# Sixth round beside the first FFN, eight slots in a last round, and both selections behind the last search piece

## The chip, the cores and the metric

The kernel runs on one NeuronCore of a Trainium2 chip. The metric is device time in microseconds of one execution; lower is better.

## What is computed

Sixteen sequences of 256 tokens with 128 features (4096 tokens) pass through two layers. Each layer adds `s * g` to its input `x`, where `xn = layernorm(x)`, `s` is an attention output and `g = silu(ffn(xn))`:

```
layer 0: s = attention, 16 heads of 8, one shared key and value head
         g = silu(shared expert (512 wide) + 15 routed experts (256 wide), gates of the top 3 + xn)
         x = x + s * g
layer 1: s = causal attention, 16 heads of 8, of each query row only the 32 largest scores stay
         (top_k, then softmax over them, then values, then the output projection)
         g = silu(8 experts (512 wide), top 2 of each token, each expert's output times its mean weight)
         x = x + s * g
```

All is float32 in the reference.

## The kernel before, in words

The tokens are cut into 8 chunks of 512 (two sequences each). All work is laid out by `plan()` (L127) as a list of *frames*. A frame holds some steps, which are tiles or slots, and at most one *round*. Each engine walks the same list of frames and steps in its own in-order instruction stream, and the streams meet in semaphores alone. So a step's place sets the order on an engine and not a time.

- **F frames** carry a chunk's layer-0 FFN (the "first FFN"): 34 tiles of 128 hidden features (`TILES0`). Per tile TensorE multiplies with three passes (L799 to L801) and multiplies down (L808), ScalarE applies GELU (L1100), and GpSimd multiplies a routed expert's tile with its gate (L1631). The chunk's tiles are split evenly over `FRAMES_F` frames; chunk 0 has one frame without a round, chunk 1 sixteen tiles without one and then `FRAMES_F1` = 4 frames.
- **X frames** carry a chunk's layer-0 attention, 16 pairs of heads in 2 frames: scores (L886), row maxima on VectorE (L1332), transposed scores (L898), exponentials (L1161), values (L936).
- **G frames**, the *last rounds*, come after all chunks. Each has `SLOTS_G` slots. From frame `FFN_FROM` = 6 on, over `FFN_FRAMES` = 26 frames, 97 steps of the layer-1 FFN (23 listed tiles of 512 token rows, 4 steps each, and 5 for the lag) are spread evenly over the slots: gate and up products (L824 to L826), SiLU and copy on ScalarE (L1109, L1110), their product on GpSimd (L1637), down (L838). In the last nine G frames GpSimd gathers the layer-1 FFN output of a chunk with eight indirect DMAs (L1732), adds the two halves (L1739), ScalarE takes the SiLU (L1271), GpSimd multiplies with `sall` and adds to `xall` (L1746, L1748), and SP stores the chunk.

A **round** is one sixth of a sequence's layer-1 attention; there are 16 x 6 = 96, numbered through, in F, X and G frames from chunk 1 on. It has two *thirds*. For both, VectorE does a search in 8 pieces: piece 0 finds each row's 8 largest scores (`MAX8`, L1357) and writes the negated maximum (L1383), piece 1 replaces them by a mark (`MATCH_REPLACE8`, L1364), and pieces 2 to 4 and 5 to 7 find and mark the next 8 three times for the first and the second third. ScalarE takes the exponentials (`exp1`, L1147) after piece 1. The *selection* (L1371) then keeps the exponentials whose score was marked; in X frames GpSimd does it instead (L1756). In the frame after, TensorE *turns* the selected numbers (L907), ScalarE empties the turned bank (L1168), and TensorE multiplies with the values (L922). The scores of the round that follows (L853, L858) are made in the frame before it, after `exp1` has freed the bank. Queries and keys for a later round are projected (`qk1`, L955, L956), copied by ScalarE (L1197, L1202), split by GpSimd (L1769) and *spread* by ScalarE (L1132) `SPREAD_LAG` steps later.

Where a part stands in a frame is a share of its steps, `k = int(share * steps)`: `SCORES_AT` for the next round's scores, `TURN_AT` and `VALUES_AT` for the two thirds of the round before, `EXP_AT` for the exponentials, `QK_AT` for the projections. The `*_TILE` names give the tiles of the F frames at which the chunk's own projections (q0, k0, v0) and the earlier chunk's ending (o0 outputs, standard deviation, norm, router logits, ranks) are done; VectorE does such a part one step later. On TensorE a step comes in this order: the tile or FFN step, the next round's scores, turns, values, shared work. On ScalarE: GELU or X exponentials, `exp1`, the step's SiLU, emptying, outputs, spread, shared work (the projections' copies among it).

VectorE takes as many pieces in a step as this line says, and selects here:

```python
upto = max(done, -(-8 * (k + 1) // n_steps))
...
if n not in by_pool:
    if piece == SELECT_A:
        select(both[0])
    if piece == 7:
        select(both[1])
```

Of the kernel before, what the change touches and what calls it, by code (L numbers as in the profile page):

```python
# [57 lines left out]


F0_TILES = 16  # L60
FRAMES_F1, FRAMES_F, FRAMES_X = 4, 5, 2
SLOTS_G = 5
DOWN_LAG = 3
SPREAD_LAG = 2
FFN_FROM, FFN_FRAMES = 6, 26


SCORES_AT = dict(F=0.6, X=0.6, G=0.45)
TURN_AT = dict(F=(0.0, 0.3), X=(0.0, 0.3), G=(0.0, 0.3))
VALUES_AT = dict(F=(0.5, 0.8), X=(0.6, 0.75), G=(0.5, 0.8))  # L70

EXP_AT = dict(F=0.25, X=0.25, G=0.25)
QK_AT = dict(F=0.3, X=0.3, G=0.3)

V1_AT = (1, 0.15)
O1_AT = ((1, 0.45), (1, 0.9))
ATT1_AT, Y1_AT = (2, 0.1), (3, 0.0)

O0_TILE, STD_TILE, LN_TILE, LOGITS_TILE, RANK_TILE = (1, 3, 5, 7), 8, 10, 12, 15
Q0_TILE, K0_TILE, V0_TILE = (18, 21, 24, 25), 27, 32  # L80

SELECT_A = 6
POOL_SELECTS = "X"

PIECES_X = 5
# [41 lines left out]
def plan():  # L127
    frames, taken = [], 0

    def add(kind, chunk, groups, searched=True):  # L130
        nonlocal taken
        for g, steps in enumerate(groups):
            frames.append(Frame(kind, chunk, steps, taken if searched else None,
                                steps[0] == 0, g == len(groups) - 1))
            taken += searched
# [12 lines left out]
    first_g = len(frames)  # L148
    add("G", NCH, [list(range(SLOTS_G))] * (LAST + 1 - taken))

    def use(fr, k, name):
        fr.uses.setdefault(k, []).append(name)
# [16 lines left out]
    for fr in frames:  # L169
# [3 lines left out]
        for j in range(2, HG * NSEQ):  # L173
            if 3 * j // 2 - 2 == fr.n:
                use(fr, fr.at(QK_AT[fr.kind]), ("qk1", j))
        if r == V1_AT[0]:
            use(fr, fr.at(V1_AT[1]), ("v1", s))
        for q in range(2):
# [12 lines left out]
    n_steps = STEPS1 + DOWN_LAG + 2  # L191
    slot_of = [SLOTS_G * FFN_FROM + q * SLOTS_G * FFN_FRAMES // n_steps for q in range(n_steps)]
    step1 = {(first_g + u // SLOTS_G, u % SLOTS_G): q for q, u in enumerate(slot_of)}
    for j in range(LISTED):
        u = slot_of[PER_E1 * (j - 1) + 1] if j else slot_of[0] - 2
        use(g[u // SLOTS_G], u % SLOTS_G, ("x1", j))
    return frames, first_g, step1


def build(nc, A, out):  # L200
# [5 lines left out]
    with ExitStack() as ctx:  # L206
# [439 lines left out]
        for f, fr in enumerate(frames):  # L646
            if fr.kind == "X" and fr.first:
                uses += [("ffn", fr.chunk), ("m", fr.chunk, 0)]
            for k, u in enumerate(fr.steps):
# [6 lines left out]
                for m in range(2):  # L656
                    if fr.n and k == fr.at(VALUES_AT[fr.kind][m]):
                        outputs_before[1, 2 * fr.n - 2 + m] = n_out
# [79 lines left out]
        with nc.Block(no_gpsimd_drain=True) as blk:  # L738
# [49 lines left out]
            def _(pe):  # L788
# [113 lines left out]
                def turn(n2):  # L902
                    if n2:
                        pe.wait_ge(pts_ready, n2)
                    numerators_ready(pe, n2)
                    for m in range(4):
                        last = nc.tensor.transpose(PT[:, m * P:(m + 1) * P], e1[:, n2 % 3, m * P:(m + 1) * P],  # L907
                                                   ident[:, :])
                    last.then_inc(turned, 1)
# [124 lines left out]
                for f, fr in enumerate(frames):  # L1034
# [16 lines left out]
                    for k, t in enumerate(fr.steps):  # L1051
# [8 lines left out]
                        if (f, k) in step1:  # L1060
# [3 lines left out]
                            if 0 <= n1 - DOWN_LAG < STEPS1:  # L1064
                                down1(n1 - DOWN_LAG)
                        if follows is not None and k == (fr.at(SCORES_AT[fr.kind]) if fr.n is not None else len(fr.steps) - 1):
                            scores1(follows)
                        if fr.n:
                            for m in range(2):
                                if k == fr.at(TURN_AT[fr.kind][m]):  # L1070
                                    turn(2 * fr.n - 2 + m)
# [6 lines left out]
                        for m in range(2):  # L1078
                            if fr.n and k == fr.at(VALUES_AT[fr.kind][m]):
                                values1(2 * fr.n - 2 + m)  # L1080
# [11 lines left out]
            def _(act):  # L1092
# [181 lines left out]
                for f, fr in enumerate(frames):  # L1274
# [11 lines left out]
                    for k, t in enumerate(fr.steps):  # L1286
# [10 lines left out]
                        if fr.n:  # L1297
                            for m in range(2):
                                if k == fr.at(TURN_AT[fr.kind][m]):
                                    empty(2 * fr.n - 2 + m)  # L1300
                        if fr.kind == "X" and t % 2 and t >= 3:
                            output0(c, t // 2 - 1)
                        for m in range(2):
                            if fr.n and k == fr.at(VALUES_AT[fr.kind][m]):
                                output1(2 * fr.n - 2 + m)
                        later = [(name, left - 1) for name, left in later]
                        for name, left in later:
                            if left == 0:
                                spread(name[1])
                        later += [(name, SPREAD_LAG) for name in fr.has(k) if name[0] == "qk1"]  # L1310
                        for name in fr.has(k):
# [15 lines left out]
            def _(dve):  # L1327
# [47 lines left out]
                def search(n, piece):  # L1375
# [18 lines left out]
# [3 lines that stand above are left out]
# [228 lines left out]
            def _(pool):  # L1625
# [146 lines left out]
                for f, fr in enumerate(frames):  # L1772
                    c = fr.chunk
                    for k, t in enumerate(fr.steps):
# [6 lines left out]
                        if fr.kind == "F":  # L1781
# [4 lines left out]
                            if c and 18 <= t < 18 + 2 * CT:  # L1786
                                tail_scatter(c - 1, t - 18)
                        if f == first_g + 3 and k == SLOTS_G - 1:
                            tail_slots(NCH - 1)
                            for n in range(2 * CT):  # L1790
                                tail_scatter(NCH - 1, n)
                        if (f, k) == (first_g + 4, SLOTS_G - 2):
                            for j in range(2):
# [97 lines left out]
```

## Time and profile before

| what | value |
|---|---|
| median of 3 runs | 2064.3 us (2060.77 to 2065.52) |
| the profiled execution's own time | 2059.36 us |
| its span, first to last instruction | 2057.6 us |
| its mean granted TensorE clock | 0.885 of full speed |
| instructions | 37955 |
| busy: TensorE, VectorE, ScalarE, GpSimd | 78%, 72%, 66%, 48% of the span |

The numbers come from one profiled execution. PE is TensorE's matmuls, PEld its weight loads, DVE VectorE, ACT ScalarE, POOL GpSimd, SP the queue of the plain DMAs. L12 is a line of the kernel. PEclk is the granted TensorE clock as a share of full speed. An engine's "idle before" is the time it stood still just ahead of an instruction, and the name behind the arrow is what ended that time. Busy TensorE isn't TensorE at its peak, since the ends of pipelined matmuls are modelled.

### The profile page before, as it was taken

Reading aid. Unit: us, or ns where it says so; the run is one execution under the profiler, and the core shown is the slowest. Engines: PE = TensorE matmul, PEld = TensorE weight load, DVE = VectorE, ACT = ScalarE, POOL = GpSimd, SP = SyncE. Lnnn points to the kernel's source line nnn. Section 1 sums busy time; section 2 is a strip of 40 time slices with the busy share of each in tenths; the row PEclk is TensorE's granted clock in tenths of the full one; section 3 lists DMA queues with packets and bytes.
Section 4 is the critical chain, followed back from the end, with each engine's and each line's share of the span. In section 5 each row is a group of like instructions: output and inputs, shape, how many; then the busy total and the mean of one; then the engine's idle time right before and its main releaser. Section 6 shows DMA issues by size and latency. Waiting matters only on the chain. (4 is left out here: it accounts for less than half of the span.)

```text
span 2057.6 us, 37955 instructions
## 1 busy us (share of the span) xinstructions
PE 1606.8 (78%) x12094; PEld 1166.7 (57%) x12094; DVE 1487.6 (72%) x6699; ACT 1348.4 (66%) x2758; POOL 995.5 (48%) x897
## 2 busy tenths in 40 slices
PE   3799888988888888988988886678887878856243
PEld 3456455555555555555555554467777777744232
DVE  5124878778878768777888858968684867799654
ACT  2456768767767758667668665378886878844342
POOL 2343723723724713722723631357776777512664
PEclk9999999999999989999999998579998999955555
DMA  4232211211212201211211120112222222100111
GB/s 151 63 112 48 81 43 38 83 52 38 91 43 48 87 38 37 73 62 32 67 73 37 48 87 4 35 48 68 78 65 65 63 72 73 37 6 11 42 40 33
DMA packets 42920, 117.03 MB, mean 57 GB/s; under 512 B 7425, under 2 KB 16402, under 8 KB 41938
## 3 DMA queue, kind: packets, MB, share of 16 engines
q1 hardware_dynamic: 27312, 74.87, 11.5%
q0 software_dynamic: 12928, 38.55, 6.0%
q8 instruction: 98, 1.61, 0.3%
q10 hardware_dynamic: 2482, 1.19, 0.2%
q14 instruction: 100, 0.82, 0.1%
HBM read 102.00 MB, written 46.66 MB: 72 GB/s over the span
## 5 line engine op out<-in xcount | busy, mean ns | idle before, releaser
L1631 POOL TENSOR_TENSOR hb<-hb,gate 128x512 f32<-128x512 f32 x240 | 309.1, 1298 | 271.3 <-ACT hb L1100 270.4
L1364 DVE MATCH_REPLACE8 xr<-top,xr 128x96 f32<-128x96 f32 (+6 forms) x1344 | 402.3, 306 | 0.0
L1357 DVE MAX8 top<-xr 128x8 f32<-128x96 f32 (+6 forms) x1344 | 355.6, 310 | 8.2 <-DVE att L1409 7.0
L1332 DVE TENSOR_REDUCE mx<-ps 128x2 f32<-128x512 f32 x256 | 163.8, 686 | 168.9 <-PE ps L886 165.0
L808 PE MATMUL ps<-hb,w 128*128 128x512 f32 x544 | 282.1, 610 | 0.0
L1769 POOL TENSOR_TENSOR q<-full,high 128x256 fp32r<-128x256 f32 x64 | 47.6, 743 | 442.5 <-ACT high L1202 439.0
L907 PE MATMUL ps<-ident,e 128*128 128x128 f32 x768 | 140.7, 314 | 133.7 <-ACT pts L1168 81.2
L1100 ACT ACTIVATE hb<-ps,b 128x512 f32<-128x512 f32 x272 | 183.2, 683 | 92.2 <-PE ps L801 90.7
L1371 DVE SCALAR_TENSOR_TENSOR e<-xr,e 128x448 f32<-128x448 f32 (+1 forms) x164 | 147.6, 900 | 102.0 <-ACT e L1147 99.2
L799 PE MATMUL ps<-xhi,w1hi 128*128 128x512 f32 x272 | 174.5, 641 | 33.9 <-ACT hb L1100 26.5
L907 PEld LDWEIGHTS ps<-ident,e 128*128 128x128 f32 x768 | 104.4, 161 | 156.6 <-ACT pts L1168 90.4
L1147 ACT ACTIVATE e<-ps,nm 128x32 f32<-128x32 f32 (+7 forms) x512 | 150.2, 388 | 21.1 <-DVE xr L1364 20.1
L824 PE MATMUL ps<-w1lo,w1hi 128*128 128x256 f32 x368 | 118.3, 322 | 57.7 <-ACT hb L1110 38.5
L1168 ACT ACTIVATE pts<-ps 128x512 f32<-128x512 f32 x192 | 116.5, 607 | 67.1 <-PE ps L907 66.6
L1357 DVE MAX8 top<-ps 128x8 f32<-128x32 f32 (+7 forms) x512 | 119.3, 297 | 52.6 <-PE ps L858 47.5
L1161 ACT ACTIVATE hb<-ps 128x512 f32<-128x512 f32 x192 | 106.9, 597 | 58.0 <-PE ps L898 56.1
L898 PE MATMUL ps<-q,gate 128*128 128x256 f32 x512 | 114.2, 324 | 29.8 <-DVE mx L1332 25.4
L1364 DVE MATCH_REPLACE8 xr<-top,ps 128x96 f32<-128x96 f32 (+6 forms) x448 | 135.2, 311 | 0.1
L886 PE MATMUL ps<-gate,q 128*128 128x256 f32 x512 | 111.6, 329 | 20.4 <-DVE mx L1332 9.0
L808 PEld LDWEIGHTS ps<-hb,w 128*128 128x128 f32 x544 | 99.1, 195 | 28.9 <-issue 14.4
L1132 ACT ACTIVATE qbd<-q,group 128x256 fp32r<-128x256 f32 x256 | 108.9, 502 | 9.3 <-POOL q L1769 8.9
L858 PE MATMUL ps<-k,qbd 128*128 128x32 f32 (+7 forms) x512 | 113.5, 340 | 0.0
(252 smaller groups left out, 4153.4 us busy)
## 6 DMA issues: line engine op xcount, KB each, us to landing
gate<-gates_t SPq DMA_DIRECT2D x120, 256.0 KB, 3.2
raw<-in_w_dram SPq DMA_DIRECT2D x1, 2176.0 KB, 14.0
w<-in_w_dram SPq DMA_DIRECT2D x1, 2176.0 KB, 17.6
xall<-in_x_dram SPq DMA_DIRECT2D x4, 512.0 KB, 6.9
out_dram<-xall SPq DMA_DIRECT2D x8, 256.0 KB, 2.3
slots_x<-g,idx POOLq DMA_INDIRECT x64
w<-slots_y,slots POOLq DMA_INDIRECT x64
wq<-in_wq_dram ACTq DMA_DIRECT2D x2, 256.0 KB
```

Of the source, the lines that this page charges most:

```text
L799: nc.tensor.matmul(o, w1hi[:, f], xhi[:, :], start=True, stop=False)
L808: nc.tensor.matmul(ACC, w2[:, t, :], hb[:, t % HB, :], start=(t == 0), stop=False).then_inc(down_done, 1)
L824: nc.tensor.matmul(o, w_hi[j % 2][:, w], x1hi[j % 2][:, x], start=True, stop=False)
L907: last = nc.tensor.transpose(PT[:, m * P:(m + 1) * P], e1[:, n2 % 3, m * P:(m + 1) * P], ident[:, :])
L1100: nc.scalar.activation(hb[:, t % HB, :], ps[:, B_H0 + t % 2, :], ACT.Gelu, bias=b1[:, t:t + 1]).then_inc(act_done, 1)
L1147: last = nc.scalar.activation(e1[:, n2 % 3, c0:c0 + w], S1[:, m, c0:c0 + w], ACT.Exp, bias=nm1[:, m, i:i + 1], scale=SCALE)
L1168: nc.scalar.activation(pts[:, n2 % 2, :], PT, ACT.Copy).then_inc(pts_ready, 1)
L1332: nc.vector.reduce_max(mx0[:, u // 2 % 2, :, 32 * g + R_MAX], ps[:, slot_at["M", h] % 3, :].rearrange("p (q k) -> p q k", k=SEQ), AX_X).th ...
L1357: nc.vector.max(top, src).then_inc(top_found, 1)
L1364: nc.vector.match_replace(rest, top, src, TAKEN).then_inc(top_taken, 1)
L1371: nc.vector.scalar_tensor_tensor(out=e, in0=spaced(xr[:, n2 % 3, :], first, step, count, width), scalar=IS_TAKEN, in1=e, op0=ALU.is_lt, op ...
L1631: nc.gpsimd.tensor_tensor(h, h, gate[:, e % 4, :], ALU.mult).then_inc(gated, 1)
```

## The change

Only the plan's numbers change; no function does.

- A chunk's F tiles are split over 6 frames in place of 5 (from chunk 2 on), each with a round, so that 54 rounds instead of 48 stand beside the chunks, and 42 G frames follow instead of 48.
- A G frame has 8 slots in place of 5. The layer-1 FFN stays in G frames 6 to 31, its 97 steps on 208 slots instead of 130.
- The first third is selected behind piece 7 (`SELECT_A`), right ahead of the second, no longer behind piece 6.
- The spread comes 3 steps after its projection instead of 2.
- Shares move. In a G frame, in slots (of 5 before, of 8 after): exponentials 1 to 2, projection 1 to 2, next scores 2 to 3, turns 0 and 1 to 0 and 3, values 2 and 4 to 4 and 6. In an F frame of 6 tiles: turns to 0 and 3, values to 1 and 5, next scores at 3, exponentials at 1. In an X frame of 8 pairs: next scores 4 to 6, projection 2 to 1.
- Some tiles of the chunk's own uses move by one.

```diff
-FRAMES_F1, FRAMES_F, FRAMES_X = 4, 5, 2
-SLOTS_G = 5
+FRAMES_F1, FRAMES_F, FRAMES_X = 4, 6, 2
+SLOTS_G = 8
 DOWN_LAG = 3
-SPREAD_LAG = 2
+SPREAD_LAG = 3
 FFN_FROM, FFN_FRAMES = 6, 26
...
-SCORES_AT = dict(F=0.6, X=0.6, G=0.45)
-TURN_AT = dict(F=(0.0, 0.3), X=(0.0, 0.3), G=(0.0, 0.3))
-VALUES_AT = dict(F=(0.5, 0.8), X=(0.6, 0.75), G=(0.5, 0.8))
+SCORES_AT = dict(F=0.6, X=0.75, G=0.45)
+TURN_AT = dict(F=(0.0, 0.6), X=(0.0, 0.3), G=(0.0, 0.45))
+VALUES_AT = dict(F=(0.3, 0.9), X=(0.6, 0.75), G=(0.5, 0.8))
...
-QK_AT = dict(F=0.3, X=0.3, G=0.3)
-
-V1_AT = (1, 0.15)
+QK_AT = dict(F=0.3, X=0.15, G=0.3)
+
+V1_AT = (1, 0.0)
...
-O0_TILE, STD_TILE, LN_TILE, LOGITS_TILE, RANK_TILE = (1, 3, 5, 7), 8, 10, 12, 15
-Q0_TILE, K0_TILE, V0_TILE = (18, 21, 24, 25), 27, 32
-
-SELECT_A = 6
+O0_TILE, STD_TILE, LN_TILE, LOGITS_TILE, RANK_TILE = (0, 2, 4, 6), 8, 9, 12, 14
+Q0_TILE, K0_TILE, V0_TILE = (18, 20, 22, 25), 27, 31
+
+SELECT_A = 7
```

## Rows read from the trace of the kernel before

**Rows 1.** The page's first part: busy us, share of the span, instructions.
```profile
PE 1606.8 (78%) x12094; PEld 1166.7 (57%) x12094; DVE 1487.6 (72%) x6699; ACT 1348.4 (66%) x2758; POOL 995.5 (48%) x897
```
**Rows 2.** Windows of the last rounds: us, busy (instructions) by engine, clock, DMA.
```profile
core 0: us, PE busy (x) PEld busy (x) DVE busy (x) ACT busy (x) POOL busy (x), PEclk, DMA share, GB/s
1807.20:1888.50 81.30, 49.48 (x435) 37.35 (x435) 79.61 (x426) 38.32 (x99) 11.14 (x15) 0.58 0.01 4
1888.50:2057.60 169.10, 64.11 (x581) 47.36 (x581) 104.45 (x542) 65.44 (x135) 91.50 (x90) 0.53 0.14 37
1347.60:1807.20 459.60, 375.05 (x3546) 343.50 (x3547) 327.75 (x1569) 369.01 (x867) 311.36 (x256) 0.92 0.20 63
```
**Rows 3.** F windows: chunk 0, chunk 6, and sum and mean of chunks 2 to 7.
```profile
70.00:133.80 63.80, 62.58 (x194) 37.16 (x195) 1.12 (x2) 33.44 (x50) 44.10 (x35) 0.95 0.36 120
944.00:1051.20 107.20, 93.89 (x584) 57.84 (x585) 90.28 (x391) 78.43 (x144) 62.89 (x57) 0.97 0.27 82
sum 624.80, PE 558.25 PEld 346.60 DVE 486.19 ACT 453.42 POOL 358.80; mean PE 93.04 PEld 57.77 DVE 81.03 ACT 75.57 POOL 59.80
```
**Rows 4.** Line L1383, the minus-max of a round, in 1807.2 to 1888.5.
```profile
L1383 DVE TENSOR_SCALAR nm<-top x8: 171/172/173, 1807.2 to 1888.5; 128x6 f32<-128x6 f32 x8
```
**Rows 5.** Line L799, first matmul of a tile: ns, first and last start; chunks 0, 1, 7.
```profile
L799 PE MATMUL ps<-xhi,w1hi x34: 390/793/796, 71.2 to 126.5; 128*128 128x512 f32 x34
L799 PE MATMUL ps<-xhi,w1hi x34: 397/580/1057, 174.7 to 265.4; 128*128 128x512 f32 x34
L799 PE MATMUL ps<-xhi,w1hi x34: 397/504/1415, 1100.4 to 1200.8; 128*128 128x512 f32 x34
```
**Rows 6.** Groups in chunk 6's F window, 944.0 to 1051.2: busy, mean ns, idle before.
```profile
L1631 POOL TENSOR_TENSOR hb<-hb,gate 128x512 f32<-128x512 f32 x30 | 38.8, 1305 | 24.5 <-ACT hb L1100 24.4
L1371 DVE SCALAR_TENSOR_TENSOR e<-xr,e 128x448 f32<-128x448 f32 (+1 forms) x10 | 13.0, 1300 | 0.2
L1383 DVE TENSOR_SCALAR nm<-top 128x6 f32<-128x6 f32 x6 | 9.4, 1572 | 0.7
L1407 DVE RECIPROCAL rc<-ps 128x16 f32<-128x16 f32 x6 | 1.5, 253 | 11.4 <-PE ps L943 11.4
```
**Rows 7.** Groups in the free rounds, 1807.2 to 1888.5.
```profile
L1364 DVE MATCH_REPLACE8 xr<-top,xr 128x160 f32<-128x160 f32 (+6 forms) x99 | 29.6, 308 | 0.0
L907 PE MATMUL ps<-ident,e 128*128 128x128 f32 x53 | 14.2, 417 | 22.9 <-DVE e L1371 21.5 <-ACT pts L1168 1.4
L1371 DVE SCALAR_TENSOR_TENSOR e<-xr,e 128x448 f32<-128x448 f32 (+1 forms) x14 | 8.4, 601 | 0.2
L1383 DVE TENSOR_SCALAR nm<-top 128x6 f32<-128x6 f32 x8 | 1.4, 172 | 0.9
```
**Rows 8.** Groups beside the layer-1 FFN, 1347.6 to 1807.2.
```profile
L824 PE MATMUL ps<-w1lo,w1hi 128*128 128x256 f32 x368 | 118.3, 322 | 57.7 <-ACT hb L1110 38.5 <-ACT more L1110 12.1 <-POOL w1lo L1676 6.7
L1371 DVE SCALAR_TENSOR_TENSOR e<-xr,e 128x448 f32<-128x448 f32 (+1 forms) x52 | 47.1, 905 | 35.5 <-ACT e L1147 34.6
```
**Rows 9.** Timeline, 1570 to 1576: start, us, what, idle before.
```profile
1570.71 1.28 ACT L1147 ACT_TABLE_LOAD   x1 [0.18 <-ACT w1lo L1264]
1572.00 1.51 ACT L1147 ACTIVATE e<-ps,nm 128x32 f32<-128x32 f32 x5
...
1573.53 1.28 ACT L1109 ACT_TABLE_LOAD   x1
...
1575.53 0.58 PE L824 MATMUL ps<-w1lo,w1hi 128*128 128x256 f32 x1 [4.36 <-ACT hb L1110]
```
**Rows 10.** Lines L1732 (gathers) and L1702 (row scatters): ns, first and last start.
```profile
L1732 POOL DMA_INDIRECT w<-slots_y,slots x64: 940/945/1446, 1883.2 to 2024.6; - x64
L1702 POOL DMA_INDIRECT slots_y<-mx,row_of x12: 1001/1030/1218, 1386.6 to 1801.6; - x12
```
**Rows 11.** Waits, 1880 to 2057: us in total, times, longest.
```profile
ACT w L1271 <- POOL w L1739: 65.7, 7, 11.6
POOL q L1769 <- ACT high L1202: 42.1, 5, 11.4
```
**Rows 12.** DMA issues: count, median us to landing.
```profile
slots_y<-mx,row_of POOLq DMA_INDIRECT x12, 2.7
```

## The prediction

> **What bounds the kernel now.** Read first the busy shares: no engine is busy throughout, TensorE 78%, VectorE 72%, ScalarE 66% [rows 1]. So the kernel has stages with different limits, and the windows by stage come next. The reader is to see that VectorE is busy 79.6 of 81.3 us in the seven rounds behind the FFN slots, that TensorE is busy 375 and ScalarE 369 of 459.6 us in the 26 rounds beside them while VectorE has 132 us idle, and that no engine is full in the last nine rounds, beside the gathers [rows 2]. Beside a chunk's first FFN (five rounds, six chunks) TensorE is busy 93.0 and VectorE 81.0 of 104.1 us, as means of the six windows [rows 3].
>
> So a round costs VectorE a full slot of time where nothing else is wanted, and beside the first FFN VectorE has a mean of 23 us idle per chunk. The change moves six rounds from the first place to the second.
>
> **The removed end.** The plan has 96 rounds. Before, 6 + 6x7 = 48 stand beside the chunks and 48 are last rounds; after, 6 + 6x8 = 54 and 42. The FFN keeps its 26 frames from frame 6 on, and the gathers keep the last nine. What disappears is six of the seven rounds between them. Seven of them last 81.3 us, from the first to the eighth minus-max at 1807.2 and 1888.5 [rows 4], 11.6 each; six are **-69.7 us**. They issue no DMA. Their shared work (query and key projections, values, outputs) is tied to round numbers and moves with them, and every round number keeps its distance to the end.
>
> **The added rounds beside the first FFN.** Three ways to price one:
> - From TensorE's spans of the first matmul of a tile (34 tiles): 55.3 us with no round (chunk 0), 90.7 with four, and 93.5, 97.1, 95.1, 94.2, 97.3, 100.4 with five, mean 96.3; of the six the last is shown [rows 5]. The fifth round by itself is worth 96.3 - 90.7 = 5.6; the average of five is (96.3 - 55.3)/5 = 8.2, which still holds the earlier chunk's norm and routing.
> - TensorE's busy time: (93.0 - 62.6)/5 = 6.1 a round, 93.0 being the mean of the six windows [rows 3].
> - VectorE's: a free round is 79.6/7 = 11.4 busy. Beside the gate multiplies the minus-max takes 1572 ns against 172, and a selection 1300 against 601 [rows 6, 7]: 1.40 + 2x0.70 = 2.8 more, so 14.2. Busy goes from a mean of 81 to 95, in the worst chunk from 90.3 to 104.5. That fits in a window of 104 + 8 = 112.
>
> I take 8.0, as TensorE is the nearest to full and the sixth round also tightens the order: 6x8.0 = **+48 us**. The bounds are 3 (TensorE takes half of its 6.1 out of its own 11 us of idle time) and 14.2 (VectorE's whole price, its idle time kept). ScalarE's part, two table loads of 1283 ns and five to six exponentials, lies in its own idle time: it is busy 75.6 of these windows [rows 3].
>
> The Trainium skill bears on this term, in its page "SBUF — State Buffer", section "SBUF: two separate sides": VectorE and GpSimd share a port pair as an exclusive lock, and the one that comes second waits for the whole instruction of the other. The trace agrees in kind: the minus-max and the selection are what grows, beside GpSimd multiplies of 1305 ns each [rows 6, 7]. If each of the three met a whole multiply, 3x1305 = 3.9 us would be added in place of 2.8, a round would be 15.3, and the rule makes the pair of selections put back to back the worst place for it; it is the price of the first rival at its upper end, 6x15.3 = 92.
>
> **The FFN slots, five to eight a frame.** The 97 steps stay in 26 frames, 3.7 a frame; only their order against the round's pieces changes. Where does TensorE wait there? At the first matmul of a step, 57.7 us in all, for ScalarE's copy of the step before in the most part [rows 8]. The timeline shows one: TensorE idles 4.36 us until 1575.53, because ScalarE does a table load, five exponentials and a second load (4.1 us) ahead of that step's SiLU [rows 9]. Before, the exponentials are in slot 1, ahead of the step of slot 1, and only the second turn and sometimes the projections (1 us) stand between that step and the next. After, they are in slot 2 of 8. With a step in slot 2, projections, scores and second turn cover the wait before the step in slot 4; with steps in 1 and 3, slot 1's SiLU is already out and TensorE has a whole step to do. Against that, exponentials and projection (table 1.28 + 1.5 + 1.8 + back 1.28) can now stand in one piece before a SiLU. Bounds: all 57.7 us gained; or 1.8 us more in half of the 17 rounds of the 26 that have a projection (two in three), 15 lost. I take **-8 us**, one seventh of the upper gain, since it is an order and no work is taken away.
>
> **Selection behind the last piece.** VectorE waited 34.6 us, 12 times, for the exponentials at the selection in the FFN stage [rows 8]; the seventh piece (about 1.2 us: two searches, two replacements at some 0.3 us [rows 7]) now stands ahead of the wait. VectorE isn't the limit there, so 0; bounds -14 to +5. The price is that the first turn of the next frame needs the end of the search, not the piece before. What is queued behind that turn on TensorE is the scores of the following round, the second turn and the steps; the second turn was already waiting for this very point, and has now moved to slot 3, so the cover is 3 slots instead of 1. In the free rounds TensorE waits 21.5 us for the selection [rows 7], beside a busy VectorE, at no cost.
>
> **The tail.** Nine rounds, 169 us [rows 2]. GpSimd does eight gathers a frame at 945 ns [rows 10], an add, a multiply and an add, and waits 42 us for the projection that ScalarE makes only after its SiLU of the gathered chunk and its exponentials; ScalarE in turn waits 65.7 us for GpSimd's add [rows 11]. This loop stays. The second emptying (0.6 us) now stands behind the projection: 5 rounds, **-2.5**. Nothing is late: the last row scatter is at 1801.6 and the first gather at 1883.2 [rows 10], 81.6 us; less 69.7 leaves 12, against a landing of 2.7 [rows 12].
>
> **The rest** (places in the X frames, V1, the tiles of the o0, q0, k0 and v0 uses, a spread one slot later) at 0. These places move by one or two slots and the scores stay ahead of the round that wants them. The first o0 turn in tile 0 may make TensorE wait up to 1 us for the last output copy. Bounds -5 to +10 for all. SP's loads and GpSimd's scatters in the F frames hang on tile numbers that don't change, so no queue is passed.
>
> **Sum.** The profiled execution took 2059.4 us (span 2057.6 and 1.8 around it). 2059.4 - 69.7 + 48 - 8 - 2.5 = 2027.2. The median of the runs shown is 2064.3, 4.9 above it, so **2032 us** is the forecast, 32 us faster.
>
> **Rivals.**
> 1. VectorE becomes the limit beside the first FFN (the other side). Each window has tail work of the earlier chunk on VectorE and waits on turned outputs (11.4 us in one window [rows 6]); if this idle time stays, each chunk pays 14.2: -69.7 + 85 - 2.5 = +13, 2077 us, and 2084 at 15.3 a round. It decides from (69.7 + 2.5)/6 = 12.0 a chunk without a gain in the slots. For: chunk 6's 90.3 busy [rows 3]. Against: the mean is 81.0, and TensorE's records give 5.6 to 8.2. Chance 0.12.
> 2. The finer slots remove most of the ScalarE waits: 50 us instead of 8, 1990. For: the long waits nearly all stand at the exponentials. Against: ScalarE and TensorE are both busy over 80% there. Chance 0.10.
> 3. The finer slots stack exponentials and projection: +15 in place of -8, 2055. Chance 0.15.
> 4. The change doesn't free the end: the gathers start no earlier, because the FFN ends too close to them; the 70 us saved become waits, and 2059 to 2075 follows. Against: the 12 us that are left. Chance 0.05.
>
> The forecast itself, with 5 to 11 us a chunk and -20 to +5 for the slots, is 2002 to 2063 by the sum of the ends and 2014 to 2052 by its likely part; chance 0.55. The remaining 0.03 is unnamed.
>
> **Range and chances.** 2000 to 2066 leaves out rival 1 (0.12), most of rival 2 (0.06) and little else. Runs of this kernel differ by 0.2%, some 4 us, which is about what a measurement can tell from no change. Faster: forecast 0.54, rival 2 0.10, two thirds of rival 3 with the rest 0.14, together 0.78. Same 0.05, slower 0.17 (rival 1, half of 4, the bad end of 3 and of the unnamed).
>
> **What would show it.** 54 minus-maxes before the last rounds, 42 behind. F windows of 109 to 115 us with VectorE busy 90 to 104: above 116, the third step is wrong. One free round of 11 to 12 us ahead of the first gather; last scatter and first gather some 10 to 15 us apart. The FFN stage at 440 to 465 us with the wait at the step's first matmul below 58; above 470 the slots are wrong. Nine last rounds at 160 to 172. The prediction fails if F windows grow by over 12 us, or if the FFN stage moves by more than 20 us.

## The result and the profile after

The changed kernel takes 1982.7 us (median of 4 runs, 1979.2 to 1983.7) against 2062.5 us (2060.5 to 2065.5) in the same session: ratio 0.961, 95% interval 0.959 to 0.963, or 80 us faster. The forecast was 2032 us and its range ended at 2000. The direction was right and the size was less than half of what came.

The profiled execution has a span of 1980.7 us, 76.9 below that of before. Cut at the same events in both traces, the difference lies here:

| stretch | before, us | after, us | difference | forecast |
|---|---|---|---|---|
| start to the last chunk's FFN result (L1284) | 1208.2 | 1224.6 | +16.4 | +48 |
| to the first last round's minus-max | 48.3 | 46.7 | -1.6 | 0 |
| six last rounds ahead of the layer-1 FFN | 91.1 | 101.9 | +10.8 | 0 |
| 26 rounds beside it | 459.6 | 428.2 | -31.4 | -8 |
| free rounds | 81.3 | 11.6 | -69.7 | -69.7 |
| last nine rounds | 169.1 | 167.7 | -1.4 | -2.5 |

Free rounds and tail came as worked out. Two terms were mis-sized and both to the same side, and a stretch that the forecast had at 0 lost 10.8. The windows of the last rounds show the second, next to [rows 2] (columns as there):

```profile
1271.30:1373.20 101.90, 57.32 (x453) 44.52 (x446) 83.91 (x430) 40.59 (x96) 25.77 (x30) 0.55 0.09 28
1373.20:1801.40 428.20, 363.51 (x3537) 331.34 (x3535) 318.97 (x1568) 368.13 (x867) 311.71 (x256) 0.95 0.21 67
1801.40:1813.00 11.60, 7.34 (x64) 5.59 (x65) 11.46 (x63) 6.32 (x16) 5.78 (x7) 0.50 0.08 19
```

ScalarE's work beside the layer-1 FFN is the same as before (368 against 369 us), so none of the 31 us is work saved on ScalarE. On TensorE they are two things: its idle time fell by 20 us (459.6 - 375.1 = 84.5 before, 428.2 - 363.5 = 64.7 after), and its busy time by 11.5 us for nearly the same matmuls (3546 and 3537), while the granted clock of the stage rose from 0.92 to 0.95. The groups of that stage, next to [rows 8]; the last line is the scores' line of the kernel before:

```profile
L824 PE MATMUL ps<-w1lo,w1hi 128*128 128x256 f32 x366 | 117.8, 322 | 23.7 <-ACT hb L1110 15.4 <-ACT more L1110 7.0 <-issue 0.6
L853 PE MATMUL ps<-causal,ident 128*128 128x64 bf16 (+1 forms) x104 | 11.1, 187 | 12.2 <-ACT e L1147 11.5
L1371 DVE SCALAR_TENSOR_TENSOR e<-xr,e 128x448 f32<-128x448 f32 (+1 forms) x52 | 41.0, 816 | 42.1 <-ACT e L1147 41.5
...
L853 PE MATMUL ps<-causal,ident 128*128 128x64 bf16 (+1 forms) x104 | 12.0, 198 | 3.3 <-ACT e L1147 3.0
```

The wait at a step's first matmul fell from 57.7 to 23.7 us; 12.2 now stand at the scores instead of 3.3. The F frames: the first line is chunk 6's window, the second the sum and mean of the six, next to [rows 3]; then chunk 6's groups, next to [rows 6].

```profile
953.10:1063.50 110.40, 97.61 (x614) 61.56 (x611) 89.09 (x439) 86.17 (x155) 61.44 (x55) 0.95 0.22 77
...
sum 647.60, PE 579.50 PEld 364.25 DVE 527.22 ACT 515.74 POOL 362.42; mean PE 96.58 PEld 60.71 DVE 87.87 ACT 85.96 POOL 60.40
```
```profile
L1371 DVE SCALAR_TENSOR_TENSOR e<-xr,e 128x448 f32<-128x448 f32 (+1 forms) x12 | 12.0, 1039 | 1.4 <-ACT e L1147 1.4
L1383 DVE TENSOR_SCALAR nm<-top 128x6 f32<-128x6 f32 x7 | 1.9, 275 | 0.8
```

The mean window is 647.6/6 = 107.9 us, against 104.1 with five rounds; cut exactly at the first matmul of a tile it was 103.7, as the window of chunk 6 in [rows 3] begins 2.6 us ahead of it. TensorE is busy 3.5 us more in it (96.6 against 93.0) and idle as long as before (11.3 and 11.1). VectorE's busy time grew by 6.8 a window, not by 14.2. One reason is the row that the 14.2 was taken from: chunk 6 is the dearest of the six for the minus-max, with 9.4 of the 24.2 us that it takes in all six windows. After the change it takes 13.1 us in the six, though there are more of them, and the selections take 64.1 us for 72 where they took 64.7 for 60.

The +16.4 us up to the last chunk's FFN result are less than six windows' growth. Those are 6x4.2 = 25.3; chunk 1's F window is 3.8 shorter (98.7 to 94.9), and the seven stretches between a chunk's FFN result and the next chunk's first tile, the X frames, are together 5.3 shorter (353.5 to 348.2).

### The profile page after: what moved, and what is told of

Its sections match the earlier page's. It is cut to its first block, busy times and chain, and to the rows that moved or that the text cites. A ratio compares the mean times of both kernels' runs of the same rounds, so it can differ in the third digit from the quotient of the medians.

```text
span 1980.7 us, 37979 instructions
## 1 busy us (share of the span) xinstructions
PE 1587.2 (80%) x12094; PEld 1148.8 (58%) x12094; DVE 1454.8 (73%) x6699; ACT 1379.1 (70%) x2782; POOL 996.3 (50%) x897
## 3 DMA queue, kind: packets, MB, share of 16 engines
q1 hardware_dynamic: 27312, 74.87, 11.3%
## 4 chain that ended last, share of the span: by engine, by line
PE 31%; DVE 17%; POOL 16%; issue 16%; ACT 15%; DMA 1%; ACTq 0%; DVEq 0%; POOLq 0%
POOL hb L1631 5%; PE ps L808 5%; DVE xr L1364 5%; DVE top L1357 4%; DVE mx L1332 4%; PE ps L936 3%; PE ps L898 3%; ACT e L1147 2%; PE ps L886 2%; POOL w L1732 2%; ACT L1147 2%; POOL slots_x L1720 2%; PE ps L799 2%; PE ps L858 1%; POOL q L1642 1%
## 5 line engine op out<-in xcount | busy, mean ns | idle before, releaser
L1371 DVE SCALAR_TENSOR_TENSOR e<-xr,e 128x448 f32<-128x448 f32 (+1 forms) x164 | 133.9, 847 | 85.1 <-ACT e L1147 83.9
L799 PE MATMUL ps<-xhi,w1hi 128*128 128x512 f32 x272 | 178.0, 654 | 14.3 <-DVE xlo L1524 7.3
L907 PE MATMUL ps<-ident,e 128*128 128x128 f32 x768 | 135.1, 305 | 62.8 <-DVE e L1371 54.9
L907 PEld LDWEIGHTS ps<-ident,e 128*128 128x128 f32 x768 | 99.8, 157 | 74.2 <-issue 62.1
L886 PE MATMUL ps<-gate,q 128*128 128x256 f32 x512 | 113.2, 332 | 20.5 <-DVE mx L1332 10.5
L1756 POOL TENSOR_SCALAR xr<-xr 128x448 f32<-128x448 f32 (+1 forms) x28 | 36.5, 1302 | 168.9 <-DVE xr L1364 130.9
L1407 DVE RECIPROCAL rc<-ps 128x16 f32<-128x16 f32 x64 | 16.3, 254 | 142.1 <-PE ps L943 141.9
L922 PEld LDWEIGHTS ps<-pts,vx 128*32 128x32 f32 x3584 | 65.6, 119 | 92.9 <-issue 78.0
```

The lines of the kernel that those rows point to most:

```text
L799: nc.tensor.matmul(o, w1hi[:, f], xhi[:, :], start=True, stop=False)
L886: last = nc.tensor.matmul(o[:, q * SEQ:(q + 1) * SEQ], q0[:, j, t:t + P], kg[g][:, s * SEQ:(s + 1) * SEQ], start=True, stop=True)
L1371: nc.vector.scalar_tensor_tensor(out=e, in0=spaced(xr[:, n2 % 3, :], first, step, count, width), scalar=IS_TAKEN, in1=e, op0=ALU.is_lt, op ...
```

## The experiments

Ratios compare medians of one session with the kernel before. A difference to the changed kernel (1982.7) crosses sessions; the median of the kernel before lay between 2059.2 and 2062.5 in them, so such a difference is good to some 3 to 5 us. Stage lengths are read between the events of the table above; "F mean" is the mean of chunks 2 to 7 from the first matmul (L799) to L1284: 103.7 before, 107.9 after.

**Six frames alone.**
```diff
-FRAMES_F1, FRAMES_F, FRAMES_X = 4, 5, 2
+FRAMES_F1, FRAMES_F, FRAMES_X = 4, 6, 2
```


> Six F frames alone, all places and slots as before. The forecast's price of 8 us a chunk held for the old places and the places are what made it cheap: about 70 - 48 = 22 us faster, some 2040, with TensorE still waiting 5 us and more a chunk for ScalarE at a tile's first matmul. Rival, the spread over six frames is cheap by itself: 50 to 60 us faster, 2003 to 2013, F windows of 106 to 109 us.

2042.3 us, ratio 0.992 (0.989 to 0.995): 19 us faster. The mean of its six F windows (673.3/6) is 112.2, 8.5 above the 103.7 before, and the last chunk's FFN result comes at 1254.1, 45.9 later:

```profile
sum 673.30, PE 589.58 PEld 364.02 DVE 548.99 ACT 514.54 POOL 363.30; mean PE 98.26 PEld 60.67 DVE 91.50 ACT 85.76 POOL 60.55
```

So the forecast's 8.0 a chunk holds for the frames alone (45.9/6 = 7.7): TensorE is busy 5.2 us more a window than in [rows 3] and idle about 3 more. TensorE's wait at a tile's first matmul was already small here (0.8 us in chunk 6), unlike what was expected; that wait isn't what makes the price.

**Eight slots alone.**
```diff
-SLOTS_G = 5
+SLOTS_G = 8
```


> Eight slots alone. If the finer slots carry the FFN stage's gain of 31 us and the first six last rounds' loss of 11: about 20 us faster, 2043, FFN stage near 430 us with the wait at the step's first matmul near 24 us. Rival, the gain comes from other places (turns, selection): the stage stays at 455 to 460 us and the time within 5 us of the kernel before.

2053.0 us, 0.996 (0.994 to 0.998). The FFN stage is 441.2, the six rounds ahead of it 98.0 (+6.9): -18.4 and +6.9. More than half of the stage's gain is the slots', but the wait at the step's first matmul is still 45.1 us, where near 24 was expected; 13 us need the places too.

**All places, five frames and five slots**, as an edit of the changed kernel.
```diff
-FRAMES_F1, FRAMES_F, FRAMES_X = 4, 6, 2
-SLOTS_G = 8
+FRAMES_F1, FRAMES_F, FRAMES_X = 4, 5, 2
+SLOTS_G = 5
```

> All places, the spread lag and the selection of the changed kernel, but five F frames and five slots. If the places took TensorE's waits for ScalarE out of the F frames: F windows 3 to 5 us shorter each with no wait at the tile's first matmul, 20 to 30 us faster, about 2038. Rival, the places are worth nothing without the frames and slots: within 5 us of before.

2088.2 us, 1.013 (1.011 to 1.015): 27 us slower than before. The F mean is 111.6 and the FFN stage 465.2. Neither theory had this. Alone, the three parts give -19, -8 and +27 us and together -80: the places cost time by themselves, and fit six frames and eight slots. With the new places the last chunk's FFN result even comes later with five frames (1239.6) than with six (1224.6).

**Selection behind piece 6 again**, in the changed kernel.
```diff
-SELECT_A = 7
+SELECT_A = 6
```


> The changed kernel with the first third selected behind piece 6 again. The forecast prices the move at 0, so within 4 us of the changed kernel, 1979 to 1987. Rival, VectorE's waits at the selection (41 us beside the layer-1 FFN) grow to the front of piece 7 and shift all that follows: 8 us or more slower than the changed kernel.

1988.4 us, 0.964 (0.962 to 0.966): 6 us slower than the changed kernel, between the two expectations, and the intervals of the two ratios just overlap. The FFN stage has 436.0 (+7.8). In the four runs below that leave the last rounds of the changed kernel as they are (old turns and values of the F frames, old tiles, and each half of these), the stage is 427.8 to 433.4, so by itself it differs by 5 us and more. What is clear is the selection's own time: beside the layer-1 FFN it has a mean of 1043 ns here against 816, and 812 to 850 in those four runs. So two selections back to back, which the forecast called the worst place, are the cheaper place here.

**Turns and values of the F frames at the old shares**, in the changed kernel.
```diff
-TURN_AT = dict(F=(0.0, 0.6), X=(0.0, 0.3), G=(0.0, 0.45))
-VALUES_AT = dict(F=(0.3, 0.9), X=(0.6, 0.75), G=(0.5, 0.8))
+TURN_AT = dict(F=(0.0, 0.3), X=(0.0, 0.3), G=(0.0, 0.45))
+VALUES_AT = dict(F=(0.5, 0.8), X=(0.6, 0.75), G=(0.5, 0.8))
```

> The changed kernel with the turns (0 and 0.3) and values (0.5 and 0.8) of the F frames as before. The places are worth 4.3 us per chunk with six frames (F windows of 112.2 us with the old places, 107.9 with the new). If the second turn's place behind the next scores is the cause: F windows back to some 112 us, 20 to 25 us slower than the changed kernel, 2005. Rival, the cause is elsewhere (tiles of the chunk's own uses, selection): within 5 us of the changed kernel.

1992.5 us, 0.967 (0.965 to 0.969), 10 us slower, between the two expectations. F mean 108.7, 0.8 above, and the FFN stage 431.6, 3.4 above: not the cause of the cheap sixth round. The profiled execution is 5.4 us longer than that of the changed kernel; where the other 4 of the median lie isn't known.

**The chunk's own uses at the old tiles**, in the changed kernel.
```diff
-O0_TILE, STD_TILE, LN_TILE, LOGITS_TILE, RANK_TILE = (0, 2, 4, 6), 8, 9, 12, 14
-Q0_TILE, K0_TILE, V0_TILE = (18, 20, 22, 25), 27, 31
+O0_TILE, STD_TILE, LN_TILE, LOGITS_TILE, RANK_TILE = (1, 3, 5, 7), 8, 10, 12, 15
+Q0_TILE, K0_TILE, V0_TILE = (18, 21, 24, 25), 27, 32
```


> The changed kernel with the tiles of o0, norm, logits, rank, q0, k0 and v0 as before. If the earlier start of the chunk's ending is what shortened the F windows: 15 to 25 us slower than the changed kernel. Rival, as the forecast priced them: 0, within 5 us.

2019.6 us, 0.980 (0.977 to 0.982): 37 us slower, more than either expectation. F mean 113.3, and the last FFN result at 1264.5, later even than with six frames alone:

```profile
sum 679.80, PE 592.11 PEld 369.32 DVE 539.85 ACT 515.71 POOL 368.08; mean PE 98.68 PEld 61.55 DVE 89.97 ACT 85.95 POOL 61.35
```

Of the 32.2 us that the six windows grew, TensorE is busy for 12.6 (592.1 against 579.5) with the same matmuls, at a granted clock of 0.91 to 0.97 in place of 0.94 to 1.00, and idle for the other 19.6; ScalarE's busy time is the same and VectorE's 2.1 a window higher. So the waits cost, and TensorE's slower matmuls cost again. With all else changed, these tiles, which the forecast priced at 0, carry 40 us.

**One half of the tiles at a time**, in the changed kernel: first the ending (o0, norm, rank), then q0, k0 and v0.

> The changed kernel with the tiles of the earlier chunk's ending alone (o0 1, 3, 5, 7; norm 10; rank 15) as before. All tiles together were worth 37 us. If the ending carries them, because its parts then share tiles with the exponentials and projections of six frames (tiles 1, 6, 12): 25 to 37 us slower than the changed kernel. Rival, the chunk's own projections carry them: within 8 us.

> The changed kernel with q0, k0 and v0 alone at their old tiles (18, 21, 24, 25; 27; 32). If these carry the 37 us, since q0 in tiles 24 and 25 next to a round's projection in tile 23 queue on one buffer and one bank: 25 to 37 us slower. Rival, the ending carries them: within 8 us.

2001.6 us (0.970, 0.967 to 0.974) and 1997.8 us (0.969, 0.966 to 0.973): 19 and 15 us slower. Each was expected to carry all or nothing, and each carries its part: the F means are 111.6 and 109.5, 3.7 and 1.6 above the changed kernel, which is the 5.4 of both together. With six frames the exponentials stand in tiles 1, 6, 12, 18, 23 and 29, with five in 1, 7, 14, 21 and 28.

The ending's part arises in the first 13 tiles of a chunk. The sums and means of these tiles, from the first matmul of tile 0 to that of tile 13, in chunks 2 to 7 (232.7 us in the changed kernel, then 262.9 with the ending's old tiles):

```profile
sum 232.70, PE 195.22 PEld 130.94 DVE 199.58 ACT 195.67 POOL 82.01; mean PE 32.54 PEld 21.82 DVE 33.26 ACT 32.61 POOL 13.67
...
sum 262.90, PE 210.96 PEld 139.13 DVE 208.16 ACT 195.60 POOL 86.82; mean PE 35.16 PEld 23.19 DVE 34.69 ACT 32.60 POOL 14.47
```

That is 5.0 us a chunk, of which TensorE is idle for 2.4 and busy for 2.6, at a granted clock of 0.83 to 0.92 in place of 0.92 to 1.00. In chunk 3, where these tiles grew most, TensorE waits with the old tiles 3.6 us for VectorE's norm (L1454), 2.1 for the selection, and 1.9 and 1.8 for VectorE to free the bank of the outputs (L1414). With the new ones it waits 2.1 for the norm, 1.8 for that bank, 2.5 for ScalarE's copy (L1197), and not for the selection.

The projections' part arises in tile 24, which takes 3.6 us with the old tiles and 1.3 with the new. There q0 (L967) needs the bank of the round's projection in tile 23, and ScalarE copies that (L1197) only after a table load and five exponentials. In chunk 4 TensorE waits 3.20 us for it:

```profile
716.75 1.28 ACT L1147 ACT_TABLE_LOAD   x1 [2.45 <-DVE xr L1364]
718.04 1.50 ACT L1147 ACTIVATE e<-ps,nm 128x160 f32<-128x160 f32 x5
...
719.67 0.87 ACT L1197 ACTIVATE full<-ps,cols 128x256 f32<-128x256 f32 x2
...
720.60 1.22 PE L967 MATMUL ps<-xT,wq 128*128 128x512 f32 x1 [3.20 <-ACT full L1197]
```

The new tiles put this q0 two tiles earlier, in tile 22, ahead of these exponentials.

**Frames and tiles**, in the kernel before (six frames, the new tiles, nothing else).

> The kernel before with six F frames and the new tiles, five slots, old shares and old selection. Six frames alone came to 2042. If tiles and frames belong together: F windows at 106 to 109 us in place of 112.2, about 20 us faster than six frames alone, 2020. Rival, the tiles need the new turns and the selection too: F windows stay at 111 to 113 and the time within 6 us of 2042.

2028.6 us, 0.983 (0.977 to 0.988), some 14 us faster than six frames alone where 20 were expected; F mean 110.3. The tiles give 1.9 a chunk with the old places and 5.4 with the new ones: tiles and places belong together as well, and how much of the chunks' gain is put down to the tiles depends on what is changed first.

**Exponentials one slot earlier**, in the changed kernel.
```diff
-EXP_AT = dict(F=0.25, X=0.25, G=0.25)
+EXP_AT = dict(F=0.25, X=0.25, G=0.15)
```


> The changed kernel with the exponentials of a last round in slot 1 of 8 in place of slot 2, nothing else. If the gain beside the layer-1 FFN comes from TensorE work (projections, scores, second turn) that covers the exponentials on ScalarE: slot 1 takes cover away, the FFN stage grows from 428 to 436 to 445 us and the wait at the step's first matmul from 24 us to 35 and more. Rival, it is the spacing of the steps alone: the stage stays within 4 us.

2012.8 us, 0.977 (0.975 to 0.980): 30 us slower, all of it in the FFN stage and twice what was expected:

```profile
1371.60:1830.00 458.40, 372.85 (x3537) 339.94 (x3536) 324.50 (x1568) 369.01 (x867) 311.88 (x256) 0.92 0.21 63
```
```profile
L824 PE MATMUL ps<-w1lo,w1hi 128*128 128x256 f32 x366 | 119.9, 328 | 39.7 <-ACT hb L1110 20.3 <-ACT more L1110 18.9
```

One slot for one ScalarE instruction group undoes the whole gain of the stage (458.4 against 459.6 before). It is the place, not the spacing. Of the 30 us TensorE is idle for 21 and busy for 9, at 0.92 in place of 0.95 of the clock. Beside the 16 us more at the step's first matmul, the projections' first matmul (L955) waits 12.4 us instead of 4.0.

**Second turn at slot 2**, in the changed kernel.
```diff
-TURN_AT = dict(F=(0.0, 0.6), X=(0.0, 0.3), G=(0.0, 0.45))
+TURN_AT = dict(F=(0.0, 0.6), X=(0.0, 0.3), G=(0.0, 0.3))
```

> The changed kernel with the second turn of a last round at 0.3 (slot 2) in place of 0.45 (slot 3). If the turn behind the next scores carries the 13 us that the places add to the eight slots: FFN stage 435 to 441, 8 to 13 us slower than the changed kernel. Rival, the selection carries 8 of them and the turn little: within 5 us.

1990.6 us, 0.966 (0.964 to 0.968), 8 us slower; FFN stage 435.6 (+7.4), wait at the step's first matmul 34.3, against 23.7 in the changed kernel and 22.6 to 26.1 in the four runs that share its last rounds. The turn is part of the cover.

**The exponentials' place alone in five slots** (slot 2 of 5), in the kernel before.
```diff
-EXP_AT = dict(F=0.25, X=0.25, G=0.25)
+EXP_AT = dict(F=0.25, X=0.25, G=0.45)
```

> The kernel before with one number changed: the exponentials of a last round in slot 2 of 5 in place of slot 1. If the place of the exponentials against TensorE's covering work is what counts: the FFN stage falls from 460 to 440 to 450 us, 8 to 20 us faster than before. Rival, finer slots are needed for it (a step in nearly every slot leaves no better place): within 4 us of before, or slower, as scores in slot 2 now wait for the exponentials of the same slot.

2096.1 us, 1.018 (1.015 to 1.021): 36 us slower where 8 to 20 faster was expected. The groups of its FFN stage (485.3 us):

```profile
L824 PE MATMUL ps<-w1lo,w1hi 128*128 128x256 f32 x368 | 124.8, 339 | 18.2 <-ACT hb L1110 9.6 <-POOL w1lo L1676 5.5 <-ACT more L1110 2.8
L853 PE MATMUL ps<-causal,ident 128*128 128x64 bf16 (+1 forms) x104 | 12.0, 199 | 57.1 <-ACT e L1147 56.3
```

The wait at the step's first matmul went from 57.7 to 18.2, and came back as 57.1 at the scores, which need the bank that the exponentials free. With five slots the scores are in the same slot as the exponentials; with eight they are in the next one (2 and 3). TensorE's busy time rose by 22 us as well (375.1 to 397.3), at 0.87 of the clock in place of 0.92.

**One ScalarE table in the FFN steps**, in the kernel before and in the changed one. Exp takes the place of SiLU, so the output is another one; the round's two table loads of 1283 ns go.
```diff
-nc.scalar.activation(sg1[t % 3][:, c], ps[:, B_H0 + half, 0:SEQ], ACT.Silu)
+nc.scalar.activation(sg1[t % 3][:, c], ps[:, B_H0 + half, 0:SEQ], ACT.Exp)
```


> The kernel before with Exp in place of SiLU in the steps of the layer-1 FFN, so that ScalarE keeps one table there (the output is another one). If the table loads (2 of 1283 ns a round) and the exponentials are the block for which TensorE waits: FFN stage from 460 to 410 to 435 us, 25 to 50 us faster than before, the wait at the step's first matmul from 58 to under 30 us. Rival, ScalarE's block is hidden or replaced by another wait: under 10 us.

> The changed kernel with Exp in place of SiLU in the same steps (the output is another one). If its places already cover most of the block: FFN stage from 428 to 410 to 425 us, 5 to 20 us faster than the changed kernel, clearly less than the same edit gives in the kernel before. Rival, both kernels gain alike: 25 us and more.

Before: 2000.6 us, 0.970 (0.968 to 0.973), 59 us faster; changed: 1940.2 us, 0.941 (0.939 to 0.944), 42 us faster than the changed kernel. The windows of the two FFN stages:

```profile
1355.60:1752.40 396.80, 352.42 (x3546) 326.10 (x3547) 352.50 (x1569) 300.09 (x816) 315.50 (x256) 0.97 0.23 72
```
```profile
1375.60:1761.90 386.30, 350.30 (x3537) 322.40 (x3536) 341.88 (x1568) 301.58 (x816) 315.27 (x256) 0.97 0.23 74
```

ScalarE lost 51 instructions, 65 us of loads, and the stage lost 63 us before and 42 after. In the kernel before, 40 of the 63 are TensorE's idle time (84.5 to 44.4) and 23 its busy time (375.1 to 352.4), with the clock at 0.97 in place of 0.92; in the changed kernel 29 and 13. So the loads cost about their full length before, and two thirds of it with the new places. The difference between the kernels falls from 31 to 10.5 us. In the kernel before, the wait at the step's first matmul fell to 22.7 us, as expected; both gains were larger than expected (25 to 50, and 5 to 20), so a good part of the block is still uncovered in the changed kernel.

**Versions beyond the change**, each an edit of the changed kernel: the layer-1 FFN over 27 frames; seven F frames with it over 21; 12 slots; 16 slots.
```diff
-FFN_FROM, FFN_FRAMES = 6, 26
+FFN_FROM, FFN_FRAMES = 6, 27
...
-FRAMES_F1, FRAMES_F, FRAMES_X = 4, 6, 2
-FFN_FROM, FFN_FRAMES = 6, 26
+FRAMES_F1, FRAMES_F, FRAMES_X = 4, 7, 2
+FFN_FROM, FFN_FRAMES = 6, 21
...
-SLOTS_G = 8
+SLOTS_G = 12
...
-SLOTS_G = 8
+SLOTS_G = 16
```

> The changed kernel with the layer-1 FFN over 27 frames in place of 26, so that no last round is free of it ahead of the gathers. If the FFN's own work (97 steps of a fixed length) sets this stage: 428 + 12 us become about 430, 5 to 12 us faster than the changed kernel. Rival, each frame has its own price of exponentials and waits: the stage takes 440 and the time stays within 4 us.

> The changed kernel with seven F frames a chunk and the layer-1 FFN over 21 frames (4.6 steps a frame), six rounds more moved off the end. F windows have 20 us of idle VectorE time left, a seventh round wants 11 to 14. If the price is again 4 to 9 us a chunk and each round taken out of the FFN stage gives back its own share (428/26 less the steps' share, some 5 us): near the changed kernel, 1970 to 1995. Rival, VectorE becomes the limit there (14 us a chunk): 2010 and more.

> The changed kernel with 12 slots a last round (exponentials in slot 3, scores and second turn in 5, values in 6 and 9; the steps in every third slot). If only the order of the exponentials against steps and scores counts, 12 slots give nearly the order of 8: within 8 us of the changed kernel. Rival, finer slots keep on removing waits (24 us at the step's first matmul and 12 at the scores are left): 8 to 20 us faster, 1963 to 1975.

> The same with 16 slots (exponentials in slot 4, scores and second turn in 7, values in 8 and 12). By the first theory within 10 us of the changed kernel, by the rival 10 to 25 us faster.

1990.8 us (0.966, 0.963 to 0.969), 2050.8 (0.996, 0.994 to 0.998), 1988.2 (0.965, 0.962 to 0.968) and 1998.5 (0.969, 0.965 to 0.972). None beats the changed kernel. With 27 frames that stage and the freed round take 435.6 + 11.6 between the same rounds, 7 more than without the edit, so a frame has its own price. More slots than eight give nothing more: at 12 and 16 the stage is 433.5 and 444.8. Seven frames cost what rival 1 had for six, 1309.5 - 1224.6 = 85 us to the last FFN result, 14 a chunk, and the shorter FFN stage with the free round (407.4 for 428.2 + 11.6) gave back 32. Its runs spread from 2035 to 2060, and the stages are those of the fastest. Yet VectorE is not full there: TensorE's busy time grew by 8.9 a window, VectorE's by 10.5, and the granted clock fell to 0.89 to 0.94 from 0.94 to 1.00. What sets the price of the seventh round is not shown. The sum and mean of its six F windows (121.1 us each):

```profile
sum 726.60, PE 632.75 PEld 396.53 DVE 590.44 ACT 550.12 POOL 364.05; mean PE 105.46 PEld 66.09 DVE 98.41 ACT 91.69 POOL 60.67
```

## Why the prediction fell short, step by step

- **The removed end, -69.7.** As predicted, to the tenth: seven free rounds of 81.3 us became one of 11.6. The last row scatter starts at 1794.5 and the first gather at 1807.4, 12.9 us apart where 12 were worked out, and no gather waits for it.
- **The tail, -2.5.** Measured -1.4. The loop of GpSimd and ScalarE stayed (ScalarE waits 61.0 us for the add, against 65.7 [rows 11]).
- **The added rounds, +48, and the rest, 0.** Together they came to +16.4. For the frames alone the step was right: 45.9. What failed was the rest at 0, with bounds of -5 to +10: beside six frames all places together are worth 29.5 us (45.9 less 16.4). The tiles of the chunk's own uses alone carry 40 us with all else changed (last FFN result 1264.5 against 1224.6) and 5 with all else as before (1254.1 against 1248.7). The forecast looked at the queues that these uses pass and found none; it didn't ask which tiles hold the exponentials, the projections and the frame's start once there are six frames, and which uses fall on them.
- **The three prices of a round.** TensorE's busy time in a window grew by 3.5, not 6.1, and its idle time stayed. VectorE's price of 14.2 took its 1.40 for the minus-max from chunk 6, the dearest of the six windows (9.4 of 24.2 us); its busy time grew by 6.8.
- **The FFN slots, -8.** The mechanism was right and the size was not: -31.4. The wait at the step's first matmul fell by 34 us where a seventh of 57.7 was taken; 9 came back at the scores, and TensorE's idle time fell by 20 in all. The other 11.5 are its own matmuls at a higher granted clock, a term that the forecast didn't have. The working had the right row and the right bound and then chose low "since it is an order and no work is taken away". The runs show what a block of 1.28 + 1.5 + 1.28 us a round, 26 times, is worth: moving it by one slot cost 30 us in the changed kernel, and taking its loads out gave 63 in the kernel before. The timeline of the changed kernel shows the cover that was described, to set beside the 4.36 us of [rows 9]:

```profile
1560.26 1.28 ACT L1147 ACT_TABLE_LOAD   x1
1561.55 1.51 ACT L1147 ACTIVATE e<-ps,nm 128x160 f32<-128x160 f32 x5
1563.08 1.28 ACT L1109 ACT_TABLE_LOAD   x1
```
```profile
1560.63 0.60 PE L955 MATMUL ps<-xT,wq 128*128 128x256 f32 x2
1561.06 0.59 PE L956 MATMUL ps<-xT,wk 128*128 128x256 f32 x2
1562.43 0.20 PE L853 MATMUL ps<-causal,ident 128*128 128x64 bf16 x2 [0.77 <-ACT e L1147]
...
1563.48 0.60 PE L907 MATMUL ps<-ident,e 128*128 128x128 f32 x4
1565.09 0.38 PE L824 MATMUL ps<-w1lo,w1hi 128*128 128x256 f32 x1 [1.00 <-ACT hb L1110]
```

  While ScalarE is away for 4.1 us, TensorE does projections, scores and the second turn, and idles 0.77 and 1.00 us.
- **Selection, 0.** The move is worth about 6 us, little more than the runs differ by, and inside the bounds of -14 to +5.
- **The first six last rounds.** Not a step of the forecast, and 10.8 us of loss. VectorE's busy time is the same there (83.0 and 83.9), its idle time went from 8 to 18; the eight slots alone lengthen the stretch by 6.9, the places alone by 2.8 (94.0). The rank part waits 4.3 us for TensorE where it waited 0.2, the outputs 5.8 where 1.5. A likely reason, not tried by a run: with more slots the chunk's ending comes after fewer search pieces, and VectorE reaches each part before TensorE has it.
- **Rivals.** Rival 2 (most of the ScalarE waits go) came nearest to the slots' part. Rival 1's price of 14 a chunk is that of a seventh round, not of the sixth. Three meetings with a GpSimd multiply a round, 15.3, would have made 2084; the minus-max of chunk 6 fell to 275 ns and the selections of the six windows cost no more in all than before. The forecast took the 15.3 from the exclusive lock of VectorE and GpSimd on a shared port pair, which the Trainium skill's page "SBUF — State Buffer", section "SBUF: two separate sides", states; on that page it holds for VectorE's instructions in a two-port mode or with two inputs in SBUF, as the selection has. No run takes GpSimd's multiplies away, so the lock itself is neither shown nor refuted here.

Taken together: -33 on the chunks (+16.4 and -1.6 for +48), -23 on the slots, +11 on the first rounds and +1 on the tail make up the 45 us between the sum of 2027.2 and the profiled execution's 1982.6.

## What to carry to other kernels

When engines run fixed orders against each other, price a place by the longest block on the other engine (here two table loads and five exponentials) and list what the waiting engine has between its two meeting points; the sum of such waits in the trace is the size to start from: here the stage gave 31 us beside waits of 57.7, and a third of the 31 came through the clock. Places tuned for one cut of the work belong to that cut: an edit that looks like tidying, moving some uses by one or two tiles, was worth 40 us in the changed kernel, and all new places together cost 27 with five frames and five slots. And run the parts alone as well as the whole, since here -19, -8 and +27 made -80.

## What the runs showed of the hardware

The time of VectorE's selection of 128x448 isn't set by how much GpSimd does beside it alone: in the FFN stage it has a mean of 905 ns before [rows 8], 816 in the changed kernel, and 1426 and 1159 in the two kernels with one ScalarE table, though GpSimd's work there is the same (311 to 316 us busy). With GpSimd nearly idle, in the free rounds, it has 601 [rows 7]. That the moment at which the two meet decides is a guess; no run moves that alone. Groups of the FFN stage in the kernel before with one table:

```profile
L824 PE MATMUL ps<-w1lo,w1hi 128*128 128x256 f32 x368 | 116.4, 316 | 22.7 <-ACT hb L1110 9.4 <-POOL w1lo L1676 6.6 <-ACT more L1110 4.2
L1371 DVE SCALAR_TENSOR_TENSOR e<-xr,e 128x448 f32<-128x448 f32 (+1 forms) x52 | 74.2, 1426 | 5.4 <-ACT e L1147 4.5
```

In these runs TensorE's matmuls mostly took longer where it waited more. The granted share in the FFN stage was 0.92 before, 0.95 in the changed kernel, 0.97 with one table and 0.87 with the exponentials in slot 2 of 5, for idle times of 84.5, 64.7, 44.4 and 88.0 us; idle time alone doesn't set it, as the last and the first are near each other. In the timeline of the kernel before, a matmul took 0.28 us ahead of the 4.36 us gap and 0.41 behind it, the upper and the lower of the clock's two levels:

```profile
1569.56 0.28 PE L826 MATMUL ps<-w1lo,w1hi 128*128 128x256 f32 x1
...
1576.13 0.41 PE L826 MATMUL ps<-w1lo,w1hi 128*128 128x256 f32 x1
```

In the changed kernel, behind gaps of 0.77 and 1.00 us, the same matmul took 0.28 (from 1565.31 us on).
